# Two more softmax chunks summed on GpSimd, and the last chunk's products ahead of the last row product

## The edit

Chunks 3 and 8 join the pooled ones. Their exponentials are added by GpSimd, and their ones products on TensorE are left out. In GpSimd's list the power `W` stands at the head of the batch that uses the number next, no longer at the end of the batch before. In the last chunk, TensorE makes the value products and the chunk's own ones product before the last row product (`N3`), and waits for the pooled tile only after it.

```diff
-POOLED = [0, 1, 2, 4, 6, 7, 9]
+POOLED = [0, 1, 2, 3, 4, 6, 7, 8, 9]
 POOLED_AT = 11
 
-POOL_ORDER = [1, 2, 4, "D0", "D1", 6, 7, "D2", 9, "D3", "W"]
+POOL_ORDER = ["W", 1, 2, 3, 4, "D0", "D1", 6, 7, "D2", 8, 9, "D3"]
@@
             def batch_a(b, left=2):
                 for what in POOL_ORDER:
                     if what == "W":
-                        if left:
-                            power_c(b.next())
+                        if not b.first:
+                            power_c(b)
@@
-            def values(b, c):
+            def values(b, c, beside=None):
                 pe.wait_ge(exp_done, NC * b.n + c + 1)
                 if c == 0:
                     pe.wait_ge(acc_free, b.n + 1)
                 p = pt[c % RING_P][0:KP].rearrange("p a b -> p (a b)")
                 pooled_p = psum[0:KP].rearrange("p a b -> p (a b)")
-                if c == POOLED_AT:
-                    pe.wait_ge(pooled, pooled_at(b, POOLED[-1]))
                 for w in [0] + [1] * (c not in POOLED) + [2] * (c == POOLED_AT):
+                    if w == 2 and beside:
+                        beside()
+                    if w == 2:
+                        pe.wait_ge(pooled, pooled_at(b, POOLED[-1]))
                     for g in range(G0):
@@
                     if c + 1 < NC:
                         scores(b, c + 1)
-                    prepare(b, PRE.get(c), left)
+                    if c < NC - 1:
+                        prepare(b, PRE.get(c), left)
                     for k in pieces[1:2]:
                         max_piece(n, k)
-                    values(b, c)
+
+                    values(b, c, (lambda: prepare(b, PRE.get(c), left)) if c == NC - 1 else None)
                     prepare(b, POST.get(c), left)
```

## What the kernel has to compute

```python
q = _split_heads(query @ Wq + bq)      # query: layernorm(x), (8, 56, 128)
k = _split_heads(key @ Wk + bk)        # key = value = ctx_1024, (8, 1500, 128)
v = _split_heads(value @ Wv + bv)
scores = jnp.einsum('bhqd,bhkd->bhqk', q, k)
attn = jax.nn.softmax(scores, axis=-1)
out = jnp.einsum('bhqk,bhkd->bhqd', attn, v)
out = out.transpose(0, 2, 1, 3).reshape(query.shape[0], -1, D_MODEL)
return out @ Wo + bo
```

## Baseline

| | us |
|---|---|
| median of 3 runs (lowest, highest) | 632.63 (630.63, 635.67) |
| profiled execution, its own time | 634.97 |
| its span in the trace | 633.2 |
| busy: TensorE, VectorE, ScalarE, GpSimd | 572.0, 470.1, 335.3, 368.6 |
| first attention, batch after batch | about 50 to 281 |
| the same four, in the stretch 138.00 to 167.00 | 28.28, 25.03, 17.68, 18.08 |

### Its profile

One profiled execution on the slowest core, in us unless ns is written; L12 is line 12 of the kernel. 1 busy time (PEld: TensorE's weight loads), 2 busy tenths in 40 slices (PEclk: granted clock), 3 DMA queues, 4 the chain that ended last, 5 costly groups with the idle time before them and its releaser, 6 DMA issues.

```text
span 633.2 us, 11458 instructions
## 1 busy us (share of the span) xinstructions
PE 572.0 (90%) x4367; PEld 370.6 (59%) x4367; DVE 470.1 (74%) x923; ACT 335.3 (53%) x655; POOL 368.6 (58%) x281
## 2 busy tenths in 40 slices
PE   8879999999899999698888998989899898989894
PEld 8426465555555554356645665767576575756673
DVE  4874989888989888987797766858667675767343
ACT  2515565655655655565156665556566555653440
POOL 5034565757566658642567769394766838666320
PEclk9958999999999999989999998989999898998997
DMA  3542513040404040104164542543354253243000
GB/s 115 137 121 58 152 49 91 34 105 19 118 6 123 7 116 1 51 2 147 49 162 98 147 97 62 134 99 103 92 127 113 56 147 85 62 98 94 5 0 16
DMA packets 20376, 52.19 MB, mean 82 GB/s; under 512 B 6167, under 2 KB 10072, under 8 KB 20258
## 3 DMA queue, kind: packets, MB, share of 16 engines
q1 hardware_dynamic: 19696, 50.56, 31.1%
q10 hardware_dynamic: 626, 0.90, 0.5%
HBM read 16.42 MB, written 0.23 MB: 26 GB/s over the span
## 4 chain that ended last, share of the span: by engine, by line
PE 64%; DVE 13%; issue 8%; POOL 7%; SPq 3%; DMA 3%; ACT 2%; POOLq 0%; DVEq 0%
PE banks L1437 10%; PE banks L1185 8%; PE banks L1225 7%; PE banks L1147 7%; PE banks L1423 6%; POOL arena L992 5%; PE banks L1400 4%; PE banks L1169 4%; PE banks L1128 4%; DVE arena L619 4%; PE banks L1131 3%; DVE arena L461 3%; SPq L794 2%; DMA arena<-arena 2%; PE banks L1447 2%
## 5 line engine op out<-in xcount | busy, mean ns | idle before, releaser
L619 DVE SCALAR_TENSOR_TENSOR arena<-banks,arena 128x500 f32<-128x500 f32 x192 | 129.9, 732 | 45.5 <-POOL arena L992 23.5
L461 DVE TENSOR_REDUCE arena<-banks 112x1 f32<-112x500 f32 x192 | 124.1, 674 | 33.0 <-PE banks L1147 32.0
L946 POOL TENSOR_TENSOR arena<-arena 125x896 f32<-125x896 f32 x48 | 100.5, 2093 | 35.7 <-ACT arena L1621 34.5
L992 POOL TENSOR_TENSOR arena<-arena 128x1500 f32<-128x1500 f32 x31 | 95.9, 3093 | 39.5 <-DMA arena<-arena 38.1
L1705 ACT ACTIVATE arena<-banks 125x448 f32<-125x448 f32 (+1 forms) x112 | 57.9, 517 | 104.5 <-PE banks L1423 102.8
L1621 ACT ACTIVATE arena<-banks 125x896 f32<-125x896 f32 x96 | 87.6, 913 | 14.1 <-PE banks L1169 13.1
L1437 PE MATMUL banks<-arena 125*128 125x224 f32 x360 | 92.8, 370 | 0.2 <-issue 0.2
L628 DVE TENSOR_REDUCE arena<-banks 120x2 f32<-120x1500 f32 (+1 forms) x32 | 56.9, 1778 | 32.4 <-PE banks L1400 23.5
L1147 PE MATMUL banks<-arena 96*112 96x500 f16 x192 | 73.2, 414 | 1.2 <-DMA arena<-arena 0.8
L1423 PEld LDWEIGHTS banks<-ident,arena 120*125 120x125 f32 (+1 forms) x416 | 59.9, 190 | 22.5 <-issue 10.5
L1225 PE MATMUL banks<-arena,wk_hi 128*128 128x500 f16 x192 | 58.4, 387 | 16.2 <-DVE arena L619 14.2
(11 more groups left out here) (195 smaller groups left out, 849.5 us busy)
## 6 DMA issues: line engine op xcount, KB each, us to landing
arena<-arena SPq DMA_DIRECT2D x124, 187.5 KB, 3.4
arena<-arena SPq DMA_DIRECT2D x96, 93.8 KB, 2.2
ctx_nat<-in_ctx SPq DMA_DIRECT2D x8, 672.0 KB
ctx_nat<-in_ctx SPq DMA_DIRECT2D x5, 750.0 KB
arena<-in_ctx SPq DMA_DIRECT2D x2, 750.0 KB
ctx_nat<-in_ctx SPq DMA_DIRECT2D x3, 250.0 KB
arena<-arena SPq DMA_DIRECT2D x2, 375.0 KB, 9.5
arena<-in_cos SPq DMA_DIRECT2D x1, 750.0 KB, 4.1
```

Source lines behind the costliest of these rows:

```text
L461: dve.tensor_reduce(max3[0:112, k // 3, k % 3:k % 3 + 1], bank[0:112, 0:NB], AX.X, ALU.max)\
L619: ins = dve.scalar_tensor_tensor(out=to, in0=bank, scalar=kb[:, a:a + 1], in1=table_j[:, cols_j], op0=ALU.add, op1=ALU.mult)
L946: pool.tensor_tensor(psum[0:KP], pt[0][0:KP] if k == 1 else psum[0:KP], pt[c % RING_P][0:KP], ALU.add).then_inc(pooled, 1)
L992: pool.tensor_tensor(kr[b.s][:, a, 0:S], kr[b.s][:, a, 0:S], us[a % 2], ALU.add)\
```

## Timing with the edit

The kernel now needs 1.9% more time.

The changed kernel takes 644.09 us (median of 4 runs, 643.6 to 645.25); the kernel before takes 634.05 us beside it (4 runs). The ratio is estimated at 1.019, 95% interval 1.0155 to 1.0224 (the quotient of these two medians is 1.016): slower, and whether by as much as 2% the interval leaves open.

What follows compares the result with a forecast made beforehand. Bound: TensorE mid-batch and VectorE from a batch's last maximum to the next's first, in turns. 632.6 us plus 1.4 on each of six full batches (8.4) and 0.5 over the last two gave 641.5 us, 8 in 10 between 630 and 648.

Steps and rivals of the forecast that it cites:

- short VectorE operations that a GpSimd add holds up: First attention: a small VectorE operation on SBUF starting during a GpSimd add ends only with it; L471 0.34 us, not 0.17.
- The power of the context's statistics: Head of GpSimd's list: moving it changes nothing, as it follows diagonal 3 and precedes chunk 1 in both kernels.
- Chunk 3's hold: Chunk 3's new add, 148.66 to about 150.74, holds L471 about 1.5 us; TensorE's score piece comes 1.4 us later.
- Chunk 8's saving: Later in each batch: leaving out chunk 8's ones product on TensorE gives back 0.5 us.
- The last diagonal: Batch end: chunk 8's and 9's adds run back to back, so it comes about 1.6 us later; VectorE carries that on.
- The boundary: Between batches: chunk 11's products fill TensorE's wait for the diagonal, but what that saves is lost waiting for VectorE.
- The sum: First attention: about 1.4 us on each of six full batches, 8.4, and some 0.5 net over the last two; 8.9 added.
- The other side: New adds miss the short VectorE operations or hold them in slack: 0.7 to 0.8 us gained per batch, 627 us; faster by over 1%: 0.13.
- the 1.3 us that was said to be there at best: TensorE's time saved per batch at best, from two ones products of about 0.5 us each and the filled diagonal wait.

## Review

### Why the prediction was right, and where its terms were off

The prediction was slower, 641.5 us, by way of short VectorE operations that a GpSimd add holds up. Measured were 644.09 us, against 634.05 before, and the cause was the one named.

**The main cause.** L471, a small VectorE operation that negates two maxima in 0.17 us, waits for the end of a GpSimd add that is running: in the changed kernel all 22 executions that started during an add ended 0.03 us after it. The new add of chunk 3 lies over its first execution in a batch; the new add of chunk 8 pushes chunk 9's back, which was there before, over the fourth. They then take 1.70 and 0.82 us; behind them stand the reduction that frees TensorE's bank, and the last diagonal with VectorE's whole boundary work. A batch grew from 30.18 to 31.89 us. With L471 and L474 written as reductions and every add in place, the changed kernel took 631.12 us, 0.9989 (0.9971 to 1.0008) of the kernel before, against 1.019 without that edit; the same edit in the kernel before gave 630.22 us, 0.9973 (0.9949 to 0.9996), so the new form is not itself worth the difference. That GpSimd was merely overfull is excluded for the full batches by the same run: its adds were as long and as many. The prediction said this of any small VectorE operation on SBUF, which is too wide: L468, a reduction of the same size, took 0.16 us inside an add 22 times of 22. The power of the context's statistics, which moved to the head of GpSimd's list, had been said to stay at the same place between two batches, and it did: it follows the last diagonal and precedes chunk 1's add in both traces.

The Trainium skill, page "SBUF — State Buffer", section "Who interferes with whom", says that VectorE and GpSimd share one pair of SBUF ports as an exclusive lock for a whole instruction; that `tensor_scalar` can enter a mode that takes it, that an operation with two SBUF inputs contends with a GpSimd operation that reads SBUF, and that `tensor_reduce` never contends on this chip. The traces agree with each of the three: the `tensor_scalar` of L471 took 1.70 us under an add; L474, with two SBUF inputs, took 0.84 us instead of 0.16 the one time that it started inside a GpSimd operation, the first of two diagonals from 253.41, and ended 0.02 us after it; the reduction of L468 took 0.16 in the midst of four adds.

```profile
253.41 1.96 POOL L935 TENSOR_TENSOR arena<-ident_h,arena 112x448 f16<-112x448 f16 x2
253.51 0.84 DVE L474 SCALAR_TENSOR_TENSOR arena<-arena 112x2 f16<-112x2 f32 x1
```

**Chunk 3's hold.** Said: held 1.5 us, and TensorE's next piece 1.4 us later. Measured: L471 1.70 us long, and the piece 7.84 us after VectorE's first reduction of the batch (147.29 to 155.13), where it had been 6.55 (143.92 to 150.47): 1.29 later. With chunk 3 pooled alone (last chunk reordered) the kernel took 638.73 us, ratio 1.0128, and a batch 31.45 us, against 30.11 for the reordering alone.

**Chunk 8's saving.** Said: its product gives 0.5 us back before the last maximum. This term was too large. The fourth L471 starts 1.08 us later against that first reduction (22.55 before, 23.63 after), so of 1.29 only 0.21 came back. TensorE's products there became 0.37 us shorter in the chain of waits (0.89 before, 0.52 after), and the two score pieces behind them 0.16 longer (0.56, 0.72): the second piece now starts at 167.67, 0.06 us after VectorE's reduction frees its bank at 167.61. From there to the last reduction the chain runs through TensorE as before.

**The last diagonal.** Said: about 1.6 us later, carried into the next batch by VectorE. The end of the fourth L474 moved from 22.91 to 24.65 us after the first reduction, 1.74 later, and the next batch's first reduction 1.73 later. With chunk 8 pooled alone (again reordered) the fourth L471 took 0.83 us and the kernel 633.94 us, ratio 1.0015 (0.9991 to 1.0038): its hold and its saving nearly cancel.

**The boundary.** Said: what TensorE saves by filling the wait for the diagonal is lost waiting for VectorE. With that reordering alone the kernel took 631.65 us, 0.9981 (0.9955 to 1.0008) of before, and a batch 0.06 us less. The chain of waits of that run goes through VectorE alone from the last reduction of a batch (163.78) to the first of the next (172.97), and the score piece behind it waits 0.36 us.

**The sum.** Said: 1.4 us on six full batches and 0.5 at the end, 8.9 in all, where the measured difference of the medians was 10.0 us. The forecast time started from 632.6, the median of three runs; with the fourth it is 634.05. The terms that missed: 1.72 per batch instead of 1.4, on five batches and not six. The first batch ended 0.75 us earlier, but that mark also moved between 75.07 and 79.68 us from kernel to kernel in the other runs, so it tells nothing. Another 1.3 us came in one batch (33.20 us) through TensorE's clock, which was not foreseen, and 1.5 in the last two batches instead of 0.5. In the trace that makes 10.57 us at the end of the first attention, of which 0.57 came back in the rest.

**The other side.** The way to 627 us needed the adds to miss the short operations. With L471 and L474 not held, a usual batch took 29.77 us against 30.12 of the kernel before with the same edit. The saving of the two products and the reordering exists, but together it is 0.35 us per batch and not 0.7 to 0.8. (Nor does the 1.3 us that was said to be there at best follow from the rows named for it: two products of 0.5 and a wait of 1.10 make 2.1.) No whole run showed the saving in its total: the last batch grew by 2.05 us against the same control. There another `tensor_scalar` (L544) took 2.15 us instead of 0.25 under an add that is in both kernels, VectorE's weight preparation behind it ended 1.70 us later in the batch, and TensorE waited 5.0 us for it instead of 2.8; at the batch's end the chain of waits runs over GpSimd's last three adds, so there GpSimd's load does count. The granted clock was lower too (0.86 over the batch, 0.93 in the control), and how the 2.05 us divide among these is open. In the changed kernel the last batch has such holds as well (L438, at 279.65, takes 1.36 us instead of 0.29, and L440, at 281.30, 2.00 instead of 0.23), under the adds of chunks 4 and 6.

### What to carry to other kernels

Before work is moved to GpSimd because it has idle time, look up which short VectorE operations start in the stretch where the new instruction would run, of which form they are, and who waits for them: an operation of 0.17 us can be held for all that is left of the new one, and adds behind the new one are pushed over others. If such an operation lies on the path, write it in a form that isn't held (here a reduction over one element) before the load is moved, and measure a control with that form alone. The run here is no finished kernel: its second reduction writes zeros and leaves out the low half of the maximum, and a full form without two SBUF inputs was not tried. Two engines that take turns at setting the pace give back a saving on one of them only in its own stretch: 0.37 us of products was worth 0.21, and a wait filled at the boundary 0.06.

### What the runs showed of the hardware that was not expected

In one batch of the changed kernel TensorE, after its 1.63 us wait, ran at a granted clock of 0.50 for 3.4 us, from 219.3 to 222.7. The stretches (us, busy of each engine with counts, PEclk, DMA share, GB/s):

```profile
216.00:218.00 2.00, 1.28 (x14) 0.57 (x13) 1.93 (x3) 1.40 (x2) 2.00 (x1) 1.00 0.00 0
218.00:220.00 2.00, 1.09 (x6) 1.02 (x7) 1.97 (x5) 0.00 (x0) 1.86 (x2) 0.83 0.00 0
220.00:222.00 2.00, 2.00 (x4) 0.33 (x3) 0.04 (x1) 0.31 (x1) 1.15 (x2) 0.50 0.00 0
222.00:225.00 3.00, 3.00 (x22) 1.37 (x25) 2.83 (x6) 1.41 (x3) 0.00 (x0) 0.88 0.00 0
```

1.00 is 2.4 GHz and 0.50 is 1.2 GHz. That batch took 33.20 us instead of 31.89; the batches before it have the same wait (1.65 us in one of them) and kept 1.00. With chunk 3 pooled alone two batches took 32.8 instead of 31.45 us: there too the clock fell to 0.50 for 3.4 us, at 93.3 and 188.9, each time 0.3 to 0.4 us after such a wait had ended (of 1.65 and 1.64 us). In the five traces without waits of this length between the full batches' pieces (the kernel before, both with the reductions, chunk 8 alone, the reordering alone) the clock stays at 1.00 from 53 to 262 us. So a part of what the holds cost, 1.3 to 1.4 us each time, came through the clock. Why these three waits brought it down and the other six of 1.63 to 1.65 us did not is open.
